# Softmax of a two-head attention: the row's maximum enters as the bias of the exponential instead of a subtraction on VectorE

### What does this kernel compute?

```python
def _L1_xattn_ref(x, context, mask, Wq, Wkv, Wo):
    NUM_HEADS, SCALE = 2, 64 ** (-0.5)
    ...
    attn = jnp.einsum('bhnd,bhmd->bhnm', q, k) * SCALE
    attn = jnp.where(mask[:, None, :, :], attn, -jnp.inf)
    attn = jax.nn.softmax(attn, axis=-1)
    out = jnp.einsum('bhnm,bhmd->bhnd', attn, v)
    out = out.transpose(0, 2, 1, 3).reshape(B, N, C)
    return out @ Wo
...
x = x + _L0_xattn_ref(_layernorm(x), ctx_1024, ctx_1024, mask_BxS2_ik0, ...)
x = x + _L0_ffn_ref(_layernorm(x), ...)      # 16 experts, top 2
x = x + _L1_xattn_ref(_layernorm(x), ctx_1024, mask_BxSxS2_bf1, L1_xattn_Wq, L1_xattn_Wkv, L1_xattn_Wo)
x = x + _L1_ffn_ref(_layernorm(x), ...)      # 8 experts, top 1, and a shared one
```

### What does the change do?

The query copy (L981) multiplies by -1/8, so the scores come out negated and scaled, and the mask is added with a factor of -10. VectorE takes the minimum of each row and head (the negated maximum) into `least`, which is now double-buffered, and no longer subtracts. ScalarE's exponential reads the scores with a factor of -1 and that minimum as its bias. A bias is one value for each partition, so the exponential becomes four instructions of 128x64 (two tiles, two heads) where there was one of 128x256. Its wait is on the minimum instead of on the subtraction.

```diff
--- before.py
+++ after.py
@@ -801,7 +801,7 @@
         hide = sb("hide", [P, 2, 2, S])
         xn = sb("xn", [P, 2, C])
         xnT, qT = sb("xnT", [P, GT]), sb("qT", [P, 2, GT])
-        mx = sb("mx", [P, 2, H1])
+        least = sb("least", [P, 2, 2, H1])
         pr = sb("pr", [P, 2, 2, H1, S])
         prT = sb("prT", [P, 2, P])
         rec = sb("rec", [P, 2, H1])
@@ -816,8 +816,8 @@
         var_done, log_ready, rstd_ready = sem("var_done"), sem("log_ready"), sem("rstd_ready")
         hide_ready, passed = sem("hide_ready"), sem("passed")
         xn_ready, xk_done, xnT_ready, kx_ready = sem("xn_ready"), sem("xk_done"), sem("xnT_ready"), sem("kx_ready")
-        qv_done, qv_ready, s_done, h_done, mx_done = (sem(n) for n in ("qv_done", "qv_ready", "s_done", "h_done", "mx_done"))
-        d_ready, p_ready, t_done, prT_ready, o_done = (sem(n) for n in ("d_ready", "p_ready", "t_done", "prT_ready", "o_done"))
+        qv_done, qv_ready, s_done, h_done, least_done = (sem(n) for n in ("qv_done", "qv_ready", "s_done", "h_done", "least_done"))
+        p_ready, t_done, prT_ready, o_done = (sem(n) for n in ("p_ready", "t_done", "prT_ready", "o_done"))
         rec_done, ao_ready, aoT_done, aoT_ready, y_done = (sem(n) for n in ("rec_done", "ao_ready", "aoT_done", "aoT_ready", "y_done"))
         x_done, st_done = sem("x_done"), sem("st_done")
         block = ctx.enter_context(nc.Block(no_gpsimd_drain=True))
@@ -914,16 +914,11 @@
                         for u in range(2):
                             hb = hide[:, g % 2, u, :].rearrange("p (a k) -> p a k", a=1).broadcast_to([P, H1, S])
 
-                            last = dve.scalar_tensor_tensor(pr[:, g % 2, u, :, :], hb, 10.0, scores[:, u], ALU.mult, ALU.add)
+                            last = dve.scalar_tensor_tensor(pr[:, g % 2, u, :, :], hb, -10.0, scores[:, u], ALU.mult, ALU.add)
                         last.then_inc(h_done, 1)
                     if within(G, NG):
                         dve.wait_ge(h_done, G + 1)
-                        dve.tensor_reduce(mx[:, :, :], pr[:, g % 2, :, :, :], AX.X, ALU.max).then_inc(mx_done, 1)
-                    if within(G, NG):
-                        dve.wait_ge(mx_done, G + 1)
-                        flat = lambda t: t.rearrange("p u h k -> p (u h) k")
-                        dve.tensor_tensor(flat(pr[:, g % 2, :, :, :]), flat(pr[:, g % 2, :, :, :]),
-                                          mx[:, :, :].rearrange("p u (h a) -> p (u h) a", a=1).broadcast_to([P, 2 * H1, S]), ALU.subtract).then_inc(d_ready, 1)
+                        dve.tensor_reduce(least[:, g % 2, :, :], pr[:, g % 2, :, :, :], AX.X, ALU.min).then_inc(least_done, 1)
                     if within(G + 2, NG):
                         norm(G + 2, g % 2)
                     if within(G + AHEAD, NG):
@@ -978,7 +973,7 @@
 
             def qv(G, g):
                 act.wait_ge(qv_done, G + 1)
-                act.activation(qT[:, g % 2, :], ps_qv[:, 0:GT], ACT.Copy)
+                act.activation(qT[:, g % 2, :], ps_qv[:, 0:GT], ACT.Copy, scale=-(D1 ** -0.5))
                 for h in range(H1):
                     rows = slice(h * S, (h + 1) * S)
                     last = act.activation(vx[rows, g, :, h * D1:(h + 1) * D1],
@@ -1019,8 +1014,11 @@
                     if within(G + 1, NG):
                         qv(G + 1, (g + 1) % NB)
                     if within(G, NG):
-                        act.wait_ge(d_ready, G + 1)
-                        act.activation(pr[:, m, :, :, :], pr[:, m, :, :, :], ACT.Exp, scale=D1 ** -0.5).then_inc(p_ready, 1)
+                        act.wait_ge(least_done, G + 1)
+                        for u in range(2):
+                            for h in range(H1):
+                                last = act.activation(pr[:, m, u, h, :], pr[:, m, u, h, :], ACT.Exp, scale=-1.0, bias=least[:, m, u, h:h + 1])
+                        last.then_inc(p_ready, 1)
                     if within(G + 2, NG):
                         xk(G + 2, m)
             rounds(act, body, NG // NB)
```

### What did one profiled run look like?

How to read it: one execution, slowest core, us unless ns; L and a number is a source line. 1 busy time by engine, 2 the same in 40 slices (tenths; PEclk the granted TensorE clock), 3 DMA queues, 4 the chain that set the end, 5 groups by cost and what they waited for, 6 DMA issues and landing times. The chain is left out here.

```text
span 916.7 us, 27594 instructions
## 1 busy us (share of the span) xinstructions
PE 803.6 (88%) x9492; PEld 666.7 (73%) x9492; DVE 657.4 (72%) x2180; ACT 576.0 (63%) x1341; POOL 511.4 (56%) x626
## 2 busy tenths in 40 slices
PE   4999999999999889999971878878859999799996
PEld 2777777777777668999970555555538989689996
DVE  6699888888888746797443789999854676345554
ACT  4788889888898455666651777777746642133332
POOL 5043456565655677344347777777000666647777
PEclk9899999999999689999995899999978999989999
DMA  6110111121212845544432223233031224254431
GB/s 231 44 37 26 40 58 62 59 64 58 63 58 74 253 136 172 172 140 135 125 94 75 78 79 84 78 79 82 22 127 42 93 96 150 98 187 145 144 110 47
DMA packets 76069, 89.75 MB, mean 98 GB/s; under 512 B 23824, under 2 KB 60181, under 8 KB 75568
## 3 DMA queue, kind: packets, MB, share of 16 engines
q1 hardware_dynamic: 60544, 55.96, 20.4%
q0 software_dynamic: 14592, 32.01, 10.8%
q10 hardware_dynamic: 816, 0.26, 0.1%
HBM read 50.47 MB, written 34.03 MB: 92 GB/s over the span
## 5 line engine op out<-in xcount | busy, mean ns | idle before, releaser
L847 POOL DMA_INDIRECT a_got<-f_rows_out,f_pos_out x128 | 123.3, 963 | 41.6 <-issue 35.7
L1254 POOL DMA_INDIRECT f_rows_in<-f_xn_all,f_pos_i x96 | 93.8, 978 | 30.7 <-issue 25.6
L2045 POOL DMA_INDIRECT out<-f1e_y,f1e_ids x72 | 76.9, 1068 | 34.6 <-DVE f1e_y L2085 19.5
L1254 POOL DMA_INDIRECT f_rows_in<-f1r_xn_all,f_pos_i x60 | 57.6, 960 | 58.5 <-DVEq L1325 34.1
L1898 ACT ACTIVATE f0e_hT<-f0e_ps_h,f0e_w 128x256 f32<-128x256 f32 (+1 forms) x160 | 63.7, 449 | 37.8 <-PE f0e_ps_h L1956 37.6
L689 PE MATMUL a_ps_t<-ident,a_pr 128*128 128x128 f32 x512 | 77.3, 287 | 10.3 <-ACT a_both L626 6.0
L444 DVE TENSOR_REDUCE a_mx<-a_ps_s 128x16 f32<-128x1024 f32 x64 | 77.5, 1211 | 10.2 <-PE a_ps_s L676 10.2
L587 ACT ACTIVATE a_prT<-a_ps_t 128x512 f32<-128x512 f32 x128 | 69.5, 594 | 18.7 <-PE a_ps_t L689 18.7
L689 PEld LDWEIGHTS a_ps_t<-ident,a_pr 128*128 128x128 f32 x512 | 57.0, 144 | 32.5 <-ACT a_pr L580 19.2
L452 DVE TENSOR_TENSOR a_pr<-a_ps_s,a_mx 128x1024 f32<-128x1024 f32 x64 | 78.3, 1224 | 2.2
L1956 PE MATMUL f0e_ps_h<-f0e_xT,f0e_w 128*128 128x256 f32 (+1 forms) x320 | 77.5, 365 | 2.2 <-ACT f0e_xT L1866 1.2
(11 more groups left out here) (363 smaller groups left out, 2043.8 us busy)
## 6 DMA issues: line engine op xcount, KB each, us to landing
f1e_x<-f_rows_in SPq DMA_DIRECT2D x32, 272.0 KB, 2.7
f0e_x<-f_rows_in SPq DMA_DIRECT2D x64, 128.0 KB, 2.1
f_rows_out<-f0e_y SPq DMA_DIRECT2D x64, 128.0 KB, 2.0
f_w<-in_f_w SPq DMA_DIRECT2D x16, 257.0 KB
ctxT<-in_ctxT SPq DMA_DIRECT2D x32, 128.0 KB, 2.2
a_ctxT<-in_ctxT SPq DMA_DIRECT2D x32, 128.0 KB
a_kx<-a_kb SPq DMA_DIRECT2D x126, 32.0 KB
x_sb<-in_x SPq DMA_DIRECT2D x3, 1024.0 KB, 6.8
```

What stands on the lines that cost most here:

```text
L847: pool.indirect_dma_start(got[:, n, k, :], None, N.rows_out[:, :], bass.IndirectOffsetOnAxis(ap=N.pos_out[:, k, t:t + 1], axis=0)).then_in ...
L1254: pool.indirect_dma_start(N.rows_in, bass.IndirectOffsetOnAxis(ap=N.pos_i[:, k, t:t + 1], axis=0), self.row(t), None).then_inc(self.sent, 16)
L2045: pool.indirect_dma_start(rows_of_out, bass.IndirectOffsetOnAxis(ap=ids[:, n, u:u + 1], axis=0), y[:, n, u, :], None, bounds_check=B * S - ...
```

### How fast was the old version?

| what | value |
|---|---|
| median of 3 runs | 915.38 us (915.32 to 915.47) |
| the profiled execution, its own time | 918.31 us |
| its span | 916.7 us |
| busy in the span: PE, DVE, ACT, POOL | 803.6, 657.4, 576.0, 511.4 us |
| from 530 to 560 us, in the second attention: PE, DVE, ACT, POOL | 24.70, 27.34, 22.75, 22.99 of 30 us |
| from 560 to 590 us: PE, DVE, ACT, POOL | 24.55, 27.47, 22.16, 22.68 of 30 us |
| granted TensorE clock in both stretches | 1.00 |

### What did the forecast say?

The prediction took ScalarE and TensorE in turn to bound the round, with VectorE's saving off the path. About 31 rounds of 0.75 us add 23 us to 915.4 us: 938 us, range 925 to 948, chance of slower 0.92.

### Faster or slower?

The kernel now needs 2.0% more time.

The changed kernel takes 934.12 us (median of 4 runs, 932.86 to 935.47), the kernel before 915.42 us beside it: a ratio of 1.0202, 95% interval 1.0187 to 1.0217, slower by 18.7 us. On a second chip the two took 935.16 and 914.49 us, a ratio of 1.0223 (1.0197 to 1.0249).

A forecast was written before the change was run, and what follows sets the result against it.

The forecast's parts named there:

- What closes the round: Touched stage, 5.29 us round: ScalarE and TensorE close it in turn, so ScalarE work ahead of the output copy adds time.
- VectorE's saving is off the path: VectorE's subtraction, 0.42 us a round, goes without gain; it ended about 1.8 us before the exponential began.
- The strongest way to the other side: VectorE closes the round, ScalarE's idle 1.2 us absorbs the exponentials: 0.42 us less a round, 902 us; chance of faster 0.05.
- The price of four exponentials: ScalarE's 128x64 exponentials with bias: 0.33 us each, four 1.0 to 1.32 us; addition 0.6 to 0.9, say 0.75 us a round.
- The number of rounds: The touched stage: the addition of 0.75 us counts in about 31 rounds, 23 us in all.
- The clock: TensorE's clock, 1.00 in this stage, might fall in places as rounds lengthen, putting the time in the range's upper part.

### Why was the prediction right?

**What closes the round: right.** The prediction said that ScalarE and TensorE, not the busier VectorE, close the round in turn: ScalarE works without a gap up to the copy of the transposed outputs, TensorE waits for it and runs the output and value projections, ScalarE waits for those before it copies the queries. What is added to ScalarE ahead of the output copy lengthens the round one for one. After the change ScalarE's exponentials held it for 1.09 us a round instead of 0.44, and the round grew from 5.22 to 5.87 us: 0.65 us both times. With the same exponentials moved into ScalarE's wait for the projections, the round fell to 4.96 us and the kernel to 909.1 us (914.95 us for the kernel before on that chip).

**VectorE's saving is off the path: right in the steady rounds.** The subtraction of 0.42 us a round went. With it gone and one exponential kept, the kernel took 914.97 us against 914.95 us before, a ratio of 1.0003 (0.9985 to 1.0021); in the changed kernel VectorE's idle time ahead of the masked scores grew from 0.4 to 1.4 us a round. VectorE was 91% busy in the stage (27.3 of 30 us), yet this work was worth nothing there: in the kernel before, the subtraction ended at 550.77 us and the exponential that reads it began at 552.54 us, 1.8 us later. It is on the path in the first rounds: with the subtraction put back into the changed kernel the first three intervals between query copies became 0.8 us longer in sum, and the steady rounds stayed at 5.87 us. That kernel's median was 937.96 us against 934.12 us, and 937.67 against 935.16 us side by side on a second chip; beyond the 0.8 us this is not traced to the subtraction and stays open. The strongest way to the other side, 902 us by VectorE's saving, asked for the opposite on both counts.

**The price of four exponentials: the term was too large.** The prediction put one 128x64 exponential with a bias at 0.33 us, from instructions of other sizes (and, for the bias, of another function); it took 0.336 us. For four in a row it left open whether neighbours overlap (1.0 us) or not (1.32 us), and took 0.75 us a round as the addition, between the two. They overlap: the four took 1.06 us, and the addition was 0.65 us, so the term was 0.10 us a round too large, 31 x 0.10 = 3 us of the 4 us by which 938 lay above 934.1. The trace of before already showed an overlap of neighbours: the copy of the transposed outputs takes 0.38 us, and the one behind it starts 0.28 us after it did (549.60 and 549.88 us). Of the 0.65 us, 0.28 us are the split and 0.37 us the bias: with four exponentials but no bias the kernel took 921.9 us, with rounds of 5.50 us. The Trainium skill, page "ScalarE: Activation LUTs", section "What ACT_TABLE_LOAD costs", gives 186 ns + 0.833 ns for each column for an activation with immediates, 93 ns more for a bias read from memory, and an overlap of 93 ns back to back. The estimate from these figures is 239 and 332 ns for 64 columns; this case's traces agree, with 244 and 336 ns, and with an overlap of about 95 ns. For 256 columns the same estimate is 399 ns, and the single exponential of before took 417 ns.

**The number of rounds: a little too large.** The prediction charged the addition to all 31 intervals between the 32 query copies; 31 x 0.65 = 20.2 us, and 18.7 us were measured. The first three intervals hardly take part: they sum to 13.48 us in the changed kernel with one exponential in place of the four, and to 13.58 us with the four. The first output copy comes only in the third of them, so the wait that the exponentials lengthen is missing before it. The other 28 give 28 x 0.65 = 18.2 us.

**Before and after in the profiled executions.** The stage grew by 17.3 us: the 28 steady intervals by 18.8 us, 0.6 us of it beside a fallen clock, while the first three shrank by 1.5 us, from 15.1 to 13.6 us. The clock granted to TensorE was 0.66 between 510 and 515 us before, where TensorE's key projection took 1.06 us against 0.60 us at a clock of 1.00 and ScalarE waited 1.70 us for it; after the change the clock stood at 1.00 there. The missing subtraction can also have its part in the 1.5 us, as it cost 0.8 us there when it was put back. No run separates the two.

**The clock: a small part.** The prediction feared that longer rounds would lower the granted clock. In the profiled execution it stayed at 1.00 in most of the stage; one round took 6.35 us, beside a clock of 0.82 from 585 to 590 us. In a second profile of the same kernel, on another chip, no round took over 5.95 us.

**The main cause, in one sentence.** A bias is one value for each partition, so one exponential of 0.42 us became four with 1.06 us in all, at a place in ScalarE's order that TensorE's output projection waits for: 0.65 us in each of 28 rounds, 18.2 of the 18.7 us, and next to nothing came back, because the subtraction that was saved lay off the path (914.97 us without it and with one exponential, against 914.95 us before).

### What carries over to other kernels?

Moving work from the busiest engine to one less busy paid nothing here, because the busiest engine did not close the round. Follow one buffer round the loop, note where each engine starts without idle time and where it waits, and take an idle time that is a round trip to another engine for part of the loop, not for room, unless the new work can be placed in it. When an operand is one value for each partition, count the instructions that it forces: price the last of a block at its full duration and each of the others at its distance to the next start. When work has to go to an engine that waits for a partner, put it into the wait: the same instructions that cost 18.7 us outside it gave a kernel 6 us faster than the one before inside it. How much of the 6 us is owed to the new order alone was not run: the kernel before with its own exponential moved there is the missing comparison.

### What did the runs show of the hardware?

- A bias read from memory cost 92 ns for each exponential of 128x64: 336 against 244 ns. For instructions this short that is over a third on top.
- Neighbouring activations overlapped by about 0.095 us with and without a bias: (1.06 - 0.336) / 3 = 0.241 us from start to start with it, (0.69 - 0.244) / 3 = 0.149 us without. An exponential of 64 columns without a bias thus costs 0.15 us in a row, less than its duration says.
- Dips of the granted clock come at other places in another execution of the same work: the changed kernel with the subtraction put back had steady rounds of 5.87 and 5.95 us in one profile and three rounds of 6.5 to 6.8 us in another, on a second chip. In one of these the clock fell from 1.00 to 0.50 (from 2.4 to 1.2 GHz), a value projection of 0.69 us took 1.13 us, and the query copy behind it waited 1.80 us instead of 1.15.
